# Transformer layer on eight cores: the order of the prologue, the engine of each normalising and splitting step, and the second inverse root on Ln and Exp

**Profiler page.** How to read it: one execution, slowest core, us unless ns; L and a number is a source line. 1 busy time by engine, 2 the same in 40 slices (tenths; PEclk the granted TensorE clock), 3 DMA queues, 4 the chain that set the end, 5 groups by cost and what they waited for, 6 DMA issues and landing times.

```text
span 294.3 us, 5468 instructions; the slowest of 8 cores (290.7 to 294.3 us)
## 1 busy us (share of the span) xinstructions
PE 286.5 (97%) x1811; PEld 260.8 (89%) x1811; DVE 217.5 (74%) x486; ACT 187.1 (64%) x390; POOL 168.6 (57%) x185
## 2 busy tenths in 40 slices
PE   7699999999999999999999999999999999999995
PEld 7599999898989898989899898989898989898994
DVE  3686583666889588877977787778686878586784
ACT  2467855654766766576757585858575847576752
POOL 1646875594295968286836684486638562737010
PEclk9899999999999999999999999999999999999999
DMA  6918212443363536245533545263525251516101
GB/s 159 267 32 214 101 37 69 106 112 88 93 166 105 145 95 158 88 123 129 147 106 100 149 127 126 68 184 101 145 63 158 72 139 39 128 40 162 37 2 71
DMA packets 24572, 32.75 MB, mean 111 GB/s; under 512 B 4576, under 2 KB 21088, under 8 KB 24416
## 3 DMA queue, kind: packets, MB, share of 16 engines
q1 hardware_dynamic: 22304, 25.06, 32.2%
q0 software_dynamic: 2240, 7.34, 9.6%
HBM read 12.20 MB, written 0.52 MB: 43 GB/s over the span
## 4 chain that ended last, share of the span: by engine, by line
PE 87%; SPq 4%; DMA 4%; ACT 2%; issue 1%; POOL 0%; DVE 0%; DVEq 0%; ACTq 0%
PE ps L567 84%; SPq L466 4%; DMA w_raw_or_others<-w 3%; PE ps L712 2%; DMA xq_eg_or_moved<-blocks_or_down_raw 1%; ACT up_or_pT L736 1%; PE ps L678 1%; ACT prob_or_up_raw L822 1%; PE ps L593 1%; POOL up_or_pT L497 0%; DVE acc_y L1004 0%; SPq L436 0%; ACT w_hi L736 0%; ACT acc_y L782 0%; DVEq L156 0%
## 5 line engine op out<-in xcount | busy, mean ns | idle before, releaser
L497 POOL TENSOR_TENSOR up_or_pT<-xq_eg_or_moved,up_or_pT 128x512 fp32r<-128x512 f32 (+2 forms) x42 | 41.8, 1021 | 34.0 <-ACT up_or_pT L736 33.9
L497 POOL TENSOR_TENSOR w_lo<-w_raw_or_others,w_hi 128x512 fp32r<-128x512 f32 x31 | 40.1, 1297 | 33.2 <-ACT w_hi L736 33.1
L822 ACT ACTIVATE prob_or_up_raw<-ps,neg_max 128x256 f32<-128x256 f32 (+1 forms) x64 | 50.6, 791 | 11.0 <-DVE neg_max L961 10.9
L961 DVE CUSTOM_DVE_ANT_0 ps<-ps,mask 128x256 f32<-128x256 f32 (+1 forms) x64 | 52.4, 836 | 5.8 <-PE ps L567 4.8
L497 POOL TENSOR_TENSOR up_or_pT<-down_or_moved,up_or_pT 128x512 fp32r<-128x512 f32 (+2 forms) x42 | 42.1, 1017 | 17.8 <-ACT up_or_pT L736 17.6
L736 ACT ACTIVATE qk_hi<-ps 128x512 fp32r<-128x512 f32 x48 | 28.7, 597 | 29.8 <-PE ps L567 28.5
L916 DVE TENSOR_TENSOR qk_lo<-ps,qk_hi 128x512 fp32r<-128x512 f32 x32 | 22.0, 691 | 26.1 <-ACT qk_hi L736 26.1
L567 PE MATMUL ps<-w_lo,xT_hi 128*128 128x256 f32 x128 | 37.4, 292 | 0.0
L567 PE MATMUL ps<-xT_hi,w_hi 128*128 128x512 f32 x92 | 36.4, 396 | 0.0
L567 PE MATMUL ps<-w_hi,xT_lo 128*128 128x256 f32 x128 | 36.3, 284 | 0.0
L567 PE MATMUL ps<-xT_hi,w_lo 128*128 128x512 f32 x92 | 36.2, 394 | 0.0
(11 more groups left out here) (140 smaller groups left out, 642.7 us busy)
## 6 DMA issues: line engine op xcount, KB each, us to landing
xq_eg_or_moved<-blocks_or_down_raw SPq DMA_DIRECT2D x128, 80.0 KB, 2.3
down_or_moved<-blocks_or_relu SPq DMA_DIRECT2D x112, 80.0 KB, 2.1
w_raw_or_others<-w POOLq DMA_DIRECT2D x28, 256.0 KB, 3.5
w_raw_or_others<-w SPq DMA_DIRECT2D x4, 256.0 KB, 7.8
prob_or_up_raw<-up_w SPq DMA_DIRECT2D x2, 512.0 KB, 10.1
blocks_or_down_raw<-down_w SPq DMA_DIRECT2D x1, 1024.0 KB, 7.1
acc_y<-x_own SPq DMA_DIRECT2D x2, 256.0 KB, 3.7
w_raw_or_others<-x SPq DMA_DIRECT2D x2, 256.0 KB, 8.3
```

The source lines that it names most:

```text
L497: return pool.tensor_tensor(dst, raw, high.bitcast(F32), ALU.subtract)
L822: act.activation(prob_at(i), sc_cols(i), ACT.Exp, bias=neg_max[:, at:at + 1], scale=-1.0, accum_out=prob_sum[:, at:at + 1]).then_inc(s_exp, 1)
L961: dve.tensor_tensor_reduce(out=sc_cols(i), in0=sc_cols(i), in1=mask[:, S - 2 * P * (i + 1):S], scale=1.0, scalar=MASKED, op0=ALU.add, op1= ...
```

**Old kernel.**

| | before |
|---|---|
| median of 3 runs | 296.79 us (295.96 to 298.21) |
| the profiled execution | 296.12 us |
| its span on the slowest core (core 3) | 294.3 us (cores 290.7 to 294.3) |
| PE busy | 286.5 us, 97% |
| DVE / ACT / POOL busy | 217.5 / 187.1 / 168.6 us |
| chain that ended last | PE 87%, SPq 4%, DMA 4%, ACT 2% |

**Task.**

```python
x  # (4, 1024, 256)
xn = layernorm(x)                                    # eps 1e-5, no gain
q, k, v = xn @ Wq, xn @ Wk, xn @ Wv                  # 16 heads of 128
scores = where(causal, q @ k.T * 128 ** -0.5, -inf)
attn = (softmax(scores) @ v) @ Wo                    # Wo: (2048, 256)
top = sum of the 2 largest of xn @ gate_w            # 8 experts, one weight matrix
y = square(relu(xn @ up_w)) @ down_w + (xn @ expert_weight) * top
ffn = layernorm(y) * gamma + beta
out = x + attn + ffn
```

**Modification.**

- All four own tiles are scaled by VectorE; before, tile 1 was scaled by ScalarE behind its copy of the first Q and K weights. Of the other tiles ScalarE scales 4 and 5 and VectorE 6 and 7; before, ScalarE 5 and 6, VectorE 4 and 7.
- The low part of the expert and gate weights is made by VectorE; before, by GpSimd. GpSimd begins its steps after four scaled tiles of VectorE (before, three).
- The high part of the first head pair's Q and K weights is made by ScalarE behind the four turned tiles; before, ahead of them.
- The second group's inverse root starts from Ln and Exp on ScalarE, as the first group's did, and two VectorE steps and one correction follow; before, VectorE did it alone with an integer guess. Own copy 0 goes to ScalarE and 2 to GpSimd, the low part of V's first weights to GpSimd, the low parts of the up weights' quarters 1 and 2 to VectorE and of quarter 3 to GpSimd.
- The rest of the prologue has a new order and other banks, with six "warm" transposes in place of two; down 0 comes ahead of the last scores of head 0, and the first two flips (VectorE turns blocks of the softmax) come behind the second scores; before, all flips of head 0 came behind its last scores. A flip of head 0 writes where the raw down weights lay, so it waits for their low part.
- The matmul code has a new step kind, exhigh, that begins an expert product with its high parts. The new list has no such step, so begun() is false throughout and the expert products are issued as before.

```diff
--- before.py
+++ after.py
@@ -65,27 +65,27 @@
 PROLOGUE = [
-    ("norm", 0, 0, None), ("split", 4, 0, "pool"), ("scale", 0, 0, "dve"), ("split", 0, 0, "pool"), ("scale", 0, 1, "act"),
-    ("scale", 0, 2, "dve"), ("scale", 0, 3, "dve"), ("xturn", 0, 0, 3), ("xturn", 0, 1, 5), ("xturn", 0, 2, 1), ("xturn", 0, 3, 4),
-    ("own", 0, 3, "pool"), ("warm", 0, 0, 0), ("warm", 0, 1, 2), ("norm", 0, 1, None), ("warm", 0, 2, 0), ("expert", 0, 0, 3),
-    ("own", 0, 0, "pool"), ("scale", 0, 4, "dve"), ("split", 5, 0, "pool"), ("warm", 0, 3, 0), ("scale", 0, 5, "act"), ("expert", 0, 1, 4),
-    ("expert", 0, 2, 1), ("scale", 0, 7, "dve"), ("scale", 0, 6, "act"), ("own", 0, 1, "pool"), ("split", 5, 1, "pool"),
-    ("expert", 0, 3, 7), ("qk", 0, 2, 6), ("qk", 0, 0, 5), ("xturn", 0, 4, 4), ("xturn", 0, 5, 1), ("split", 5, 2, "pool"),
-    ("own", 0, 2, "act"), ("split", 2, 0, "dve"), ("split", 5, 3, "dve"), ("up", 0, 0, 3), ("up", 0, 1, 7), ("qk", 0, 1, 1),
-    ("hid", 0, 0, None), ("hid", 0, 1, None), ("up", 0, 2, 5), ("up", 0, 3, 7), ("hid", 0, 2, None), ("hid", 0, 3, None), ("up", 1, 0, 6),
-    ("split", 1, 0, "pool"), ("v", 0, 0, 4), ("v", 0, 1, 5), ("split", 6, 0, "pool"), ("scores", 0, 0, None), ("exp", 0, 0, None),
-    ("v", 0, 2, 7), ("v", 0, 3, 4), ("scores", 0, 1, None), ("weights", 1, 0, None), ("exp", 0, 1, None), ("up", 1, 1, 6),
-    ("exp", 0, 2, None), ("scores", 0, 2, None), ("scores", 0, 3, None), ("flip", 0, 0, None), ("flip", 0, 1, None), ("flip", 0, 2, None),
-    ("flip", 0, 3, None), ("exp", 0, 3, None), ("weights", 1, 2, None), ("down", 0, 0, 6), ("down", 0, 1, 4), ("hid", 1, 0, None),
-    ("up", 1, 2, 7), ("up", 1, 3, 5), ("hid", 1, 1, None), ("hid", 1, 2, None), ("qk", 1, 0, 1), ("qk", 1, 1, 7), ("hid", 1, 3, None),
-    ("qk", 1, 2, 4), ("qk", 2, 0, 3), ("qk", 2, 1, 6), ("weights", 1, 1, None), ("scores", 1, 0, None), ("qk", 2, 2, 4),
...
+    ("norm", 0, 0, None), ("scale", 0, 0, "dve"), ("scale", 0, 1, "dve"), ("scale", 0, 2, "dve"), ("scale", 0, 3, "dve"),
+    ("split", 4, 0, "dve"), ("warm", 0, 0, 1), ("warm", 0, 1, 0), ("xturn", 0, 0, 3), ("xturn", 0, 1, 6), ("xturn", 0, 2, 1),
+    ("xturn", 0, 3, 4), ("warm", 0, 2, 0), ("warm", 0, 3, 5), ("expert", 0, 0, 3), ("split", 0, 0, "pool"), ("own", 0, 2, "pool"),
+    ("own", 0, 0, "act"), ("split", 5, 0, "pool"), ("norm", 0, 1, None), ("expert", 0, 1, 4), ("expert", 0, 2, 3), ("scale", 0, 7, "dve"),
+    ("scale", 0, 6, "dve"), ("split", 5, 1, "dve"), ("expert", 0, 3, 7), ("scale", 0, 4, "act"), ("scale", 0, 5, "act"),
+    ("split", 2, 0, "pool"), ("qk", 0, 2, 6), ("qk", 0, 0, 5), ("own", 0, 3, "pool"), ("xturn", 0, 4, 4), ("xturn", 0, 5, 1),
+    ("split", 5, 2, "dve"), ("split", 5, 3, "pool"), ("up", 0, 0, 3), ("up", 0, 1, 7), ("own", 0, 1, "pool"), ("hid", 0, 0, None),
+    ("qk", 0, 1, 1), ("up", 0, 2, 5), ("hid", 0, 1, None), ("hid", 0, 2, None), ("up", 0, 3, 3), ("hid", 0, 3, None),
+    ("split", 6, 0, "pool"), ("v", 0, 0, 4), ("up", 1, 0, 6), ("v", 0, 1, 7), ("exp", 0, 0, None), ("scores", 0, 0, None),
+    ("scores", 0, 1, None), ("flip", 0, 0, None), ("flip", 0, 1, None), ("weights", 1, 0, None), ("exp", 0, 1, None), ("v", 0, 2, 3),
+    ("up", 1, 1, 6), ("exp", 0, 2, None), ("split", 1, 0, "pool"), ("scores", 0, 2, None), ("v", 0, 3, 4), ("down", 0, 0, 7),
+    ("exp", 0, 3, None), ("scores", 0, 3, None), ("hid", 1, 0, None), ("flip", 0, 2, None), ("flip", 0, 3, None), ("weights", 1, 2, None),
+    ("down", 0, 1, 5), ("up", 1, 2, 1), ("up", 1, 3, 6), ("hid", 1, 1, None), ("hid", 1, 2, None), ("hid", 1, 3, None), ("qk", 1, 0, 1),
+    ("weights", 1, 1, None), ("qk", 1, 1, 5), ("qk", 1, 2, 4), ("qk", 2, 0, 3), ("qk", 2, 1, 7), ("qk", 2, 2, 5), ("scores", 1, 0, None),
...
@@ -150,6 +150,15 @@
 
 
 STEPS = all_steps()
+
+
+def begun(i):
+    return any(step[:3] == ("exhigh", 0, i) for step in STEPS)
+
+
+def expert_bank(i, where):
+    early = [step[3] for step in STEPS if step[:3] == ("exhigh", 0, i)]
+    return early[0] if early else where
 
 
 def layer_kernel(nc, x, x_own, w, up_w, down_w, eg_w, causal, gamma, beta, out):
@@ -392,39 +401,17 @@
-        def own_log():
-            return tmp[:, 0:QT], guess[:, 0:QT]
-
-        def own_deviations(dve, link):
-            ts = slice(0, QT)
-            h, t, s, made = (bank(SMALL_BANK, n * NT, QT) for n in range(4))
-            g = own_log()[1]
+        def deviations_with_act(dve, link, half):
+
+            ts = slice(half * QT, half * QT + QT)
+            h, t, u, made = (bank(SMALL_BANK, (4 * half + n) * NT, QT) for n in range(4))
+            g = guess[:, ts]
             link(dve.tensor_scalar(h, moments[:, ts, 1], EPS, -0.5, ALU.add, ALU.mult))
-            dve.wait_ge(s_root, 2)
+            dve.wait_ge(s_root, 2 * half + 2)
             link(dve.tensor_tensor(t, h, g, ALU.mult))
-            link(dve.tensor_tensor(s, t, g, ALU.mult))
-            dve.scalar_tensor_tensor(out=made, in0=s, scalar=1.5, in1=g, op0=ALU.add, op1=ALU.mult)
-            dve.scalar_tensor_tensor(out=rstd[:, ts], in0=s, scalar=1.5, in1=g, op0=ALU.add, op1=ALU.mult).then_inc(s_rstd, 1)
-            dve.wait_ge(s_rstd, 1)
-            dve.scalar_tensor_tensor(out=offset[:, ts], in0=made, scalar=-1.0, in1=moments[:, ts, 0], op0=ALU.mult, op1=ALU.mult).then_inc(s_offset, 1)
-
-        def deviations_by_dve(dve, link, half):
-
-            ts = slice(half * QT, half * QT + QT)
-            h, t, s, u, again, made, var = (bank(SMALL_BANK, (7 * half + n) * NT, QT) for n in range(7))
-            g, s2, r = guess[:, ts], tmp[:, ts], tmp2[:, ts]
-            dve.tensor_scalar(h, moments[:, ts, 1], EPS, -0.5, ALU.add, ALU.mult)
-            link(dve.tensor_scalar(var, moments[:, ts, 1], EPS, None, ALU.add))
-            link(dve.tensor_scalar(g.bitcast(I32), var.bitcast(I32), -0.5, RSQRT_GUESS, ALU.mult, ALU.add))
-            link(dve.tensor_tensor(t, h, g, ALU.mult))
-            dve.tensor_tensor(s, t, g, ALU.mult)
-            link(dve.tensor_tensor(s2, t, g, ALU.mult))
-            link(dve.scalar_tensor_tensor(out=u, in0=s, scalar=5.0 / 3.0, in1=s2, op0=ALU.add, op1=ALU.mult))
-            link(dve.scalar_tensor_tensor(out=r, in0=u, scalar=1.25, in1=g, op0=ALU.add, op1=ALU.mult))
-            link(dve.scalar_tensor_tensor(out=again, in0=h, scalar=1.5 ** 3, in1=r, op0=ALU.mult, op1=ALU.mult))
-            link(dve.tensor_tensor(u, again, r, ALU.mult))
-            dve.scalar_tensor_tensor(out=made, in0=u, scalar=1.5 ** 2, in1=r, op0=ALU.add, op1=ALU.mult)
-            dve.scalar_tensor_tensor(out=rstd[:, ts], in0=u, scalar=1.5 ** 2, in1=r, op0=ALU.add, op1=ALU.mult).then_inc(s_rstd, 1)
+            link(dve.tensor_tensor(u, t, g, ALU.mult))
+            dve.scalar_tensor_tensor(out=made, in0=u, scalar=1.5, in1=g, op0=ALU.add, op1=ALU.mult)
+            dve.scalar_tensor_tensor(out=rstd[:, ts], in0=u, scalar=1.5, in1=g, op0=ALU.add, op1=ALU.mult).then_inc(s_rstd, 1)
             dve.wait_ge(s_rstd, half + 1)
             dve.scalar_tensor_tensor(out=offset[:, ts], in0=made, scalar=-1.0, in1=moments[:, ts, 0], op0=ALU.mult, op1=ALU.mult).then_inc(s_offset, 1)
 
@@ -623,15 +610,28 @@
                                        (w_hi[:, PART_V, cols], w_lo[:, PART_V, cols]), k == 0, k == KT - 1)
                     mm.then_inc(s_v, 1)
                     free[where] = (s_vlo, 3 * n + i + 1) if i < 3 else (s_vtail, n + 1)
+                elif kind == "exhigh":
+                    take(where)
+                    pe.wait_ge(s_xthi, i + 1)
+                    pe.wait_ge(s_eghi, 1)
+                    for k in range(KT):
+                        pe.matmul(bank(where, 0, GW), xq_hi[:, k, i * P:(i + 1) * P], eg_hi[:, k, :], start=k == 0, stop=False)
+                    free[where] = (s_exread, i + 1)
                 elif kind == "expert":
-                    take(where)
+                    b = expert_bank(i, where)
+                    if not begun(i):
+                        take(b)
                     pe.wait_ge(s_xtlo, i + 1)
                     pe.wait_ge(s_eglo, 1)
                     for k in range(KT):
-                        mm = three(bank(where, 0, GW), (xq_hi[:, k, i * P:(i + 1) * P], xq_lo[:, k, i * P:(i + 1) * P]),
-                                   (eg_hi[:, k, :], eg_lo[:, k, :]), k == 0, k == KT - 1)
+                        high, low = (t[:, k, i * P:(i + 1) * P] for t in (xq_hi, xq_lo))
+                        if begun(i):
+                            pe.matmul(bank(b, 0, GW), low, eg_hi[:, k, :], start=False, stop=False)
+                            mm = pe.matmul(bank(b, 0, GW), high, eg_lo[:, k, :], start=False, stop=k == KT - 1)
+                        else:
+                            mm = three(bank(b, 0, GW), (high, low), (eg_hi[:, k, :], eg_lo[:, k, :]), k == 0, k == KT - 1)
                     mm.then_inc(s_ex, 1)
-                    free[where] = (s_exread, i + 1)
+                    free[b] = (s_exread, i + 1)
                 elif kind == "up":
                     take(where)
```

(42 more changed lines are left out.)

**After the run.** The edit saved 0.58% of the run time.

| | before | after |
|---|---|---|
| median | 296.99 us (10 runs) | 295.21 us (10 runs) |
| ratio of after to before | | 0.9942, interval 0.9924 to 0.9959 |
| the profiled execution | 296.12 us | 295.45 us |
| its span on the slowest core | 294.3 us (core 3) | 293.7 us (core 1) |
| spans of its eight cores | 290.7 to 294.3 us | 291.7 to 293.7 us |

The kernel became 0.6% faster, within 1%. The page of after, its slowest core: the span, the busy times, the chain that ended last.

A forecast was written before the change was run, and what follows sets the result against it. The prediction took TensorE to bound the kernel, so only its start, clock and new prologue holes count. It summed 296.8 - 1.9 (net prologue gain) + 0.3 (new waits) = 295.2 us, range 293.5 to 297.5.

The forecast's parts named there:

- The bound: TensorE, busy 189.83 of 190 us between 80 and 270 us; only its start, clock and new prologue holes can count.
- its start of the first expert product: Ahead of the expert products: the first begins near 10.5 us in place of 11.98, 1.5 us sooner, and reaches the end.
- the second group's turning: Turning of tiles 4 to 7: it can hardly begin before 17.5 to 18 us (before, 19.50); net gain 1.5 to 2 us.
- the second term, the clock: Expert matmuls, 14 to 16 us: a clock staying high could save up to 2 us more, most of it expected lost.
- 0.3 us for new waits behind: Reordered work behind, at nearly full TensorE load: small new waits likely, 0.3 us taken off the gain.
- The first flips behind the down weights' low part: VectorE's first flips wait for that low part: likeliest place of small new waits; at worst evictions held up another 2 us.
- The two terms: The sum's two parts: 1.9 us gained in the prologue, 0.3 us given back to new waits behind.
- The second root by Ln and Exp: Ahead of tiles 4 to 7: saves about 1 us, but waits in ScalarE's order behind an up-weight copy.
- the strongest way to the other side: New 1 to 2 us hole ahead of tiles 4 to 7 lowers clock, some 2 us; flips another 2; near 299 us.

**Why the prediction was right in its time, and where its terms missed.**

- **The bound.** The prediction held that TensorE bounds the kernel, so that only the start of its unbroken work, its clock and new holes in the prologue count. So it was: both kernels are busy for 189.83 of 190 us from 80 to 270 us, and on every core the rest behind the last product of head 0 took 217.5 to 218.4 us in both. All of the difference lies ahead of 77 us.

- **The main cause.** Before, ScalarE scaled own tile 1 behind its copy of the first Q and K weights, so the turning of three tiles waited for a DMA that landed late on some cores, and on some of these TensorE's clock fell behind the hole. With the whole new head and the old order behind it, the kernel took 295.12 us, 0.9968 of before (0.9949 to 0.9986), and the slowest of eight cores went from 294.43 to 293.39 us on average. With the new order behind and the old head it took 296.51 us, ratio 1.0008. The gain is the head's. The arrival of the weights is seen in the profile of before: the three cores that had them by 8.2 us ended at 290.7 to 291.9 us, the five that got them at 9.07 or later at 293.2 to 294.3. But taking the weights off the path is not enough: with that alone (tile 1 scaled by VectorE, the weights' copy behind the turned tiles) the kernel took 295.53 us, 0.9983 of before (0.996 to 1.0005), and TensorE then waited 0.8 to 1.0 us for GpSimd's low part of the expert weights; with that part on VectorE as well, the lead was lost further on (0.9994).

- **What was mis-seen: whose gain it is.** The prediction took 1.5 us off the slowest core's 11.98 us, its start of the first expert product, and let it count for the kernel. The product did begin at 10.84 on the slowest core of after, and at 9.8 to 11.5 on all (10.3 to 12.0 before); that is 1.1 us sooner on the slowest core and 0.6 on average. But the fastest cores gained next to nothing: in a comparison on another chip the fastest of eight went from 291.74 to 291.64 us, the mean core from 293.01 to 292.35, the slowest from 294.39 to 293.10, and the spread from 0.94 to 0.52. About half of the slowest core's gain is that the cores became alike. No sentence of the prediction looked at another core than the slowest.

- **The step that was too cautious: the second group's turning, and with it the clock.** The start of that turning was put at 17.5 to 18 us, because the root would stand behind an up-weight copy and VectorE would read two expert products first. It began at 16.87 on the slowest core and at 16.1 to 17.0 on all but one. The copy was done at 13.54, ahead of the moments at 14.07. That was in part luck: in a second profile of the same kernel the copy's weights landed late on four cores, the root did stand behind it, and the offsets came 2.36 to 2.94 us behind the moments in place of 2.03. Nearly all of the second term, the clock, was won as well: 12 to 17 us ran at the upper level on all eight cores of after, where before cores 3, 5 and 7 had 0.66 to 0.73 in that stretch behind holes of 0.9 to 2.3 us ahead of the turned tiles; the 24 expert products took 3.40 us on the slowest core in place of 4.88. On the slowest cores the turning began 2.6 us sooner (16.87 against 19.50), not 1.5 to 2. Over many executions the clock is a large part of the gain: in 33 of before, 57 of 264 core spans had a mean clock of 0.994 or less and averaged 294.11 us against 292.74 for the rest; with the head of after and the order of before there was no such span in 96. The Trainium skill, "TensorE: Matmul & The Clock Gate", Part 1, describes a clock that falls to its lower level in idle time and returns with sustained work; the traces agree in so far as only cores with such a hole lost it; cores 1 and 6 of before had holes of 1.5 and 1.8 us and kept it.

- **The term that was too small: 0.3 us for new waits behind.** From the end of the turning to the last product of head 0 the slowest core of after took 58.0 us and that of before 56.2, so 1.8 us were given back. Only a part of this is the order. On cores 0 and 1 of after (core 1 is the slowest) the granted clock was 0.81 from 28 to 40 us; cores 2 and 3, at 1.00, took 56.7 and 56.4. A second profile of after, on another chip, had 1.00 on all eight cores there and took 56.4 to 56.7, on average 0.4 us more than the same head with the order of before. So where the clock held the order cost 0.4 us with the new head and 0.6 with the old, not far from the 0.3, and what the prediction left out is the stretch at 0.81, whose cause is open. With the old head the new order made the mean core 0.6 us slower (293.66 against 293.03), with a wait of 0.4 us for VectorE's squares on every core; no core of after has that wait. In return the order took a wait of 0.9 us for the first exponentials out of two cores of before; they had stood on ScalarE behind copies of moved blocks that landed late. The first flips behind the down weights' low part, which the prediction named, held TensorE up nowhere.

- **The sum.** The two terms missed in opposite ways: 2.6 us gained on the profiled slowest core in place of 1.9, and 1.8 us given back in place of 0.3. In the two profiled executions the slowest spans differ by 0.6 us only; the medians of the first comparison differ by 1.8, and on another chip the slowest cores by 1.3 on average. That the forecast of 295.2 us met 295.21 is therefore in part the meeting of two errors.

- **The second root by Ln and Exp** was held to be worth about 1 us ahead of its waits. With the root alone put back on VectorE the offsets came 2.57 us behind the moments in place of 2.03, so it is worth 0.5 us to TensorE where ScalarE is free, and nothing or less on the four cores named above where a late copy stood ahead of it (2.36 to 2.94 us); that kernel's ratio, 0.9977 (0.9959 to 0.9994), is not apart from after's (0.9942 in the first comparison, 0.9953 on another chip) by its interval.

- **What the head needs to be whole.** With three of its moves alone (tile 1 on VectorE, the weights' copy behind the turned tiles, the expert low part on VectorE) the first expert product came as early as in after, but the kernel took 296.52 us, 0.9994 of before (0.9973 to 1.0016). One part was lost ahead of the second turning: VectorE reached the second group's scaling later than TensorE needed it, and its scaling met a GpSimd split of up weights on three cores. In after that quarter's split is VectorE's own, behind the scaling, and both tiles took 0.72 us together on every core. That the meeting is part of what the rest of the head mends is argued from these rows; no run moved that split alone. The other part was lost behind: on the slowest core the clock fell to the lower level behind holes of 1.1 and 0.8 us (24 up products took 4.61 us in place of 3.1), which is the loss that the prediction named as the strongest way to the other side, and four cores waited 0.8 to 1.4 us for the first exponentials.

- **Left open:** why the moved blocks of head 0 landed up to 2.4 us later on some cores than on others that began to send them at the same time (61.96 against 59.52 us, both begun at 46.4, with three moves of the head), and whether the order behind gains anything in time once the head is early (0.9953 with it on one chip, 0.9968 without it on another). Open too is how much of the head's gain is the hole itself and how much the clock behind it, as no run changed one without the other (an estimate from the spans is that up to 0.7 of the 1.04 us on the slowest core is the clock), and whether the head or chance spared the kernel with the new head and the old order the wait for the exponentials, which four cores had with three moves of the head.

**What to carry to other kernels.**

Where the metric is the slowest of several cores, read the same step on all of them: a wait for a DMA that is 0 on one core and 2.3 us on another stands in the time of the late core, and the clock can fall behind it. Take the copies of freshly loaded weights out from ahead of work that other engines wait for, even if the engine then does the copy later, and look which load stands ahead of the work on the engine that takes it over (here the second root, behind an up-weight copy). An earlier start is kept only if each engine reaches the next meeting point earlier too; after such a move, look for the first wait behind it.

**What the runs showed of the hardware.**

- VectorE's scaling of a 128x256 tile (one tensor input in SBUF) took 0.39 to 0.41 us alone, and 0.5 to 1.5 us in several kernels where it began beside a GpSimd split or copy, ending soon behind that (1.39 us from 17.40, with a GpSimd split from 17.37 to 18.64). The Trainium skill, "SBUF — State Buffer", section "Who interferes with whom", says that VectorE in a 2-port mode, which a tensor_scalar can enter, and GpSimd hold a shared pair of ports exclusively, so that the later one blocks. The rows, of the kernel with three moves of the head, agree in that the scaling ended only behind the split. They do not fit in every point: it ended 0.14 to 0.15 us behind the split on all three cores with such a meeting, less than the 0.40 us it takes alone, and on one of them its row begins 0.08 us ahead of the split's (16.71 and 16.79) and is 1.49 us long.
- In the first comparison, cores 0 and 1 ran after at a mean granted clock of 0.81 from 28 to 40 us with TensorE never idle, and cores 4 to 7 at 0.81 to 0.93 from 24 to 32 us, while cores 2 and 3 kept 1.00. A profile of the same kernel on another chip has 1.00 in that part on all eight cores, and so has the profile of before. "TensorE: Matmul & The Clock Gate" of the Trainium skill, Part 1, tells of a peak-current limit that takes a whole die to 13/16 (0.8125) of the clock; the figure agrees, and all four cores of the second die slowed; but on the first die only two of the four cores did, and on both dies the clock was back at 1.00 by 41 us, with TensorE as busy as before.
- The same load of 256 KB let its first user, which had waited for it, start at 7.71 us on one core and at 9.96 us on another, in one execution of one program.
- Of 22 cores with a hole of 0.8 to 2.7 us ahead of the expert products, over four kernels' profiles (before; the weights off the path; the new order behind alone; three moves of the head), four fell to the lower clock in 12 to 17 us (granted 0.66 to 0.73), behind holes of 0.9, 0.9, 2.0 and 2.3 us. The longest hole, 2.65 us, left the clock at 1.00. No core with a shorter hole or none fell there. A fall cost 0.9 to 1.7 us in the 24 products behind it (4.49 to 4.88 us against 3.15 to 3.64).
